# Row sums on VectorE instead of ones-matmuls for the mean squares of an input norm

## The chip, the cores and the metric

The kernel runs on one core of a Trainium2 chip. The metric is the device time of one execution in microseconds; the time before is the median of three runs. Engines are named as in the profile: PE is TensorE's matmuls and PEld its weight loads, DVE is VectorE, ACT is ScalarE, POOL is GpSimd, and SP issues the transfers.

## What is computed

Sixteen sequences of 256 tokens with 256 features go through two layers, each added to its input. Layer 0 is a conditioned transformer block: a root-mean-square norm (the input norm), attention with 16 heads of 16, a residual, a second norm, a gated feed-forward part with 1024 hidden features, a residual. Layer 1 is attention with a key mask, then a norm with a conditioned gain and shift.

```
def _tc_rmsnorm(x, t, gw, gb, bw, bb):
    g = (t @ gw.T + gb)[:, None, :]
    b = (t @ bw.T + bb)[:, None, :]
    inv_rms = rsqrt(mean(x * x, axis=-1, keepdims=True) + EPS)
    return g * x * inv_rms + b
x = x + _attention(_tc_rmsnorm(x, t, g1w, ...), Wq, Wk, Wv, Wo)   # the input norm
x = x + _swiglu(_tc_rmsnorm(x, t, g2w, ...), gate_w, hid_w, out_w)
```

## The kernel before

Everything is held with features on partitions and tokens along the row: `X` has two blocks of 128 features by 256 tokens for each sequence. The work is a software pipeline over steps s0 = -3 to 33. In one step different sequences are in different stages: N (input norm) of sequence s+3, A (query and key projections) of s+2, V and B1 (value projection, scores for the row maxima) of s+1, B2 (scores, exponentials, values) of s, C (division, output projection, second norm) of s-1, C2 and C3 (feed-forward) of s-2 and s-3. Steps 3 to 12 and 19 to 28 are loop bodies of two steps; the first steps are ramps, and the two in which only the norm and the projections exist (-3 and -2) are called `lone`. Stage N of layer 0 exists in the 16 steps -3 to 12.

Each engine has its own in-order program, and each step walks through eight slots g = 0 to 7 in it. What an engine does in which slot is written by hand. A slot of PE holds the scores of two heads for the maxima (`s1ps`, read by DVE's `maxima`), the scores of two heads for the exponentials (`s2ps`, read by ACT), and 24 matmuls of the feed-forward part's first half into a bank F0 to F7 (`swiglu_up`) and 6 of its second half (`swiglu_down`). DVE's `swiglu` frees the F bank after ACT's tanh. The two `work` banks of PSUM are used in turn, in the order that `bank_uses` writes out: in slot 4 F4, in slot 5 `ms`, `sh0` (a transpose of the shifts for the softmax) and F5. So `sh0` takes the bank that F4 leaves.

The mean squares before: POOL squares X into `nrm` (`squares`, slot 2), PE multiplies the squares with a column of 1/256 (`mean_squares`, slot 5: eight weight loads of 128x128, each with a matmul of one column, for each norm). In steps that also hold stage C the second norm's squares, in `dg`, go through eight more in the same bank, so such a step has 16. DVE's `rsqrt` adds EPS to the columns in PSUM into `var`, POOL raises them to -0.5 (`inverse_roots`, into `rstd`), DVE spreads them on a diagonal (`diagonals`, slot 6), and a matmul with ones makes them a row over all partitions (`broadcast_rstd`, "bcN", slot 7). DVE multiplies X with it into `nrm` (`normalize`), ACT applies gain and shift and rounds to `xnh`, and POOL makes the remainder `xnl` (semaphore `n_lo`).

SP's program per step: load the next X (`load_x`), one `rows_in`, then the query and key parts to DRAM once POOL made them (`write_parts`, waits for `q_low` and `k_low`), and the stacked operands back (`read_stack`).

Of the kernel before, what the change touches and what calls it, by code (L numbers as in the profile page):

```python
# [44 lines left out]
P = 128  # L45
B = 16
# [61 lines left out]
def ms_slot(L):  # L108


    if lone(L):
        return None
    if L["N"] == 0 or L["C"] == 0:
        return 5
    return None if L["C"] is None else 6


def bank_uses(L):

    uses = []  # L120
    for g in range(SLOTS):
        if g == 0 and ramp(L):
            uses += ["Q"] * (L["A"] == 0) + ["ms"] * lone(L) + ["K"] * (L["A"] == 0)
        if g == 0 and L["A"] == 1:
            uses.append("Q")
        if g == 1 and L["C"] is not None:
            uses += ["T1a", "T1b"]
        if g == 1 and L["B2"] is not None:
            uses.append("sh1")
        if g == 1 and L["A"] == 0 and not ramp(L):  # L130
            uses.append("Q")
        if g == 2 and L["C"] is not None:
            uses.append("T2")
        if g == 3 and L["V"] is not None and L["C"] == 1:
            uses.append("V")
        if g == 3 and L["C"] is not None:
            uses.append("Wo")
        if g == q_slot(L, 1):
            uses.append("K")
        if g == 1 and L["R"] is not None:  # L140
            uses.append("bcR")
        if g == 3 and L["V"] is not None and L["C"] != 1:
            uses.append("V")
        if g == ms_slot(L):
            uses.append("ms")
        if g == 5 and L["B1"] is not None:
            uses.append("sh0")
        if g == 7 and L["N"] == 0:
            uses.append("bcN")
        if L["C2"] is not None:  # L150
            uses.append(f"F{g}")
        if g == 6 and L["C"] == 0:
            uses.append("bcC")
    return uses
# [93 lines left out]

def build(nc, xT, w0, w_ffn, w_out, w1, condT, cond_w, cond_b, rms_scale, mask, maskT, yT):
    ctx = ExitStack()  # L250
    with ctx:
# [47 lines left out]
        cond = sb("cond", [P, CCH, B], F32)  # L299
        var = sb("var", [P, 4], F32)  # L300
        power = sb("power", [P, 4], F32)
        rstd = sb("rstd", [P, 4], F32)
# [51 lines left out]
        mask_loaded = sem("mask_loaded")  # L354
        sq_n = sem("sq_n")
        sq_c = sem("sq_c")
# [49 lines left out]
        def flat(ap):  # L406
            return ap.rearrange("p a b -> p (a b)")

        block = ctx.enter_context(nc.Block())


        @block.sync
        def _(sp):
# [8 lines left out]
            def load_cond_w(i):  # L422
                sp.dma_start(flat((y, rest, crm)[i][0:DT, :, :]), cond_w[:, 512 * i:512 * (i + 1)])\
                  .then_inc(cond_w_loaded[i], 16)

            load_x(0)
            sp.dma_start(cT[:, 0, :], condT).then_inc(cond_in_loaded, 16)
# [5 lines left out]
            load_cond_w(2)  # L433
            sp.wait_ge(x_loaded, 16)
            load_x(1)
            load_raw(VO_W)
# [36 lines left out]
            def step(st):  # L473
# [12 lines left out]
                n_x, n_a, n_b1, n_b2 = st.n(3), st.n(2), st.n(1), st.n(0)  # L486
                x_before = held(16 * n_x)
                scratch_read = held(48 * (n_a - 1))
                a_split = held(n_a + 1)
# [36 lines left out]
                if L["B2"] is not None:  # L526
                    rows_in(1)
                if L["A"] is not None:
                    for piece in range(3):
# [32 lines left out]
        def _(pe):  # L562
# [186 lines left out]
            def mean_squares(st):  # L749

                bank, full = open_bank(st, "ms")
                jobs = []
                if st.L["N"] == 0:
                    after(pe, sq_n, st.n(3) + 1)
                    jobs.append((nrm[:, :, :], 0))
                if st.L["C"] is not None:
                    after(pe, sq_c, st.n(-1) + 1)
                    jobs.append((dg[:, :, :].rearrange("p (c u) t -> p c (u t)", c=FC), 2))
                for src, col in jobs:
                    for t in range(TC):  # L760
                        for c in range(FC):
                            last = mm(bank[:, col + t:col + t + 1], src[:, c, P * t:P * (t + 1)],  # L762
                                      mean1[:, :], start=c == 0, stop=c == FC - 1, skip_group_check=True)
                last.then_inc(full, 1)
# [30 lines left out]
            def step(st):  # L795
# [16 lines left out]
                for g in range(SLOTS):  # L812
                    if g == 0 and ramp(L):
                        if L["A"] is not None:
                            query_projection(st)
                        if lone(L):
                            mean_squares(st)
                        if L["A"] is not None:
# [74 lines left out]
        def _(dve):  # L893
# [127 lines left out]
            def rsqrt(st):  # L1021

                lo = 0 if st.L["N"] == 0 else 2
                hi = 4 if st.L["C"] is not None else 2
                c = slice(lo, hi)
                bank, free = opened(st, "ms")

                v.tensor_scalar(var[:, c], bank[:, c], EPS, VAR_TOP, ALU.add, ALU.min).then_inc(free, 1)

# [26 lines left out]
            def step(st):  # L1056
# [3 lines left out]
                for g in range(SLOTS):  # L1060
                    if g == 0 and ramp(L):
                        if L["A"] is not None:
                            qk_split(st, "Q", qp, 0, q_high, q_mid)
                        if lone(L):
                            rsqrt(st)
                            diagonals(st)
# [4 lines left out]
                    if g == 2:  # L1071
# [8 lines left out]
                        if L["R"] is not None:  # L1080
                            after(dve, out_stored, 16 * (st.n(-2) - B))
                            normalize(st, "bcR", crm[:, :, :], y[:, :, :])
                    if g == ms_slot(L):
                        rsqrt(st)
# [16 lines left out]
                    if g == 7 and L["N"] == 0:  # L1101
                        n = st.n(3)
                        normalize(st, "bcN", nrm[:, :, :],
                                  X[:, bass.ds(n, 1), :, :].rearrange("p o c t -> p (o c) t"))
# [223 lines left out]
        def _(pool):  # L1328
# [50 lines left out]
            def inverse_roots(st):  # L1379

                c = slice(0 if st.L["N"] == 0 else 2, 4 if st.L["C"] is not None else 2)
                b, k = st.bank("ms")
                after(pool, work_free[b], k + 1)
                p.tensor_tensor(rstd[:, c], var[:, c], power[:, c], ALU.pow).then_inc(rstd_ready, 1)

            def squares(st):
                n = st.n(3)
                after(pool, x_loaded, 16 * (n + 1))
                after(pool, n_lo, n)
                p.tensor_tensor(nrm[:, :, :], xb(n), xb(n), ALU.mult).then_inc(sq_n, 1)  # L1390

# [6 lines left out]
            def step(st):  # L1398
                L = st.L
                for g in range(SLOTS):  # L1400
                    if g == 0 and L["C3"] is not None:
                        h_low_part(st.n(-3), HC - 1)
                    if g == 0 and ramp(L):
                        if lone(L):
                            squares(st)
                            inverse_roots(st)
# [5 lines left out]
                    if g == q_slot(L):  # L1412
                        low_q(st, "Q", qp, 2, q_mid, q_low)
                    if g == 2 and L["N"] == 0 and not lone(L):
                        squares(st)
                    if g == q_slot(L, 1):
# [22 lines left out]
                    if g == 5 and L["R"] is not None:  # L1439
                        n = st.n(-2)  # L1440
                        after(pool, c_affine, 2 * (n + 1))
                        p.tensor_tensor(crm[:, :, :], crm[:, :, :], xb(n - B), ALU.add).then_inc(out_ready, 1)
                    if g == ms_slot(L):
                        inverse_roots(st)
# [79 lines left out]
```

## Time and profile before

| | |
|---|---|
| median of three runs | 972.63 us (972.04 to 974.24) |
| span of the profiled execution | 977.7 us |
| profiled execution outside its span | nothing recorded; the span stands for it |
| PE busy | 925.6 us, 95% |
| DVE, ACT, POOL busy | 576.3 us, 527.9 us, 428.4 us |
| granted TensorE clock, mean | 0.968 |

The span is 5.1 us above the median. Times within the profile are microseconds from the span's start. A granted clock of 1.00 is 2.4 GHz and 0.50 is 1.2 GHz. PE's matmuls overlap in the records (one lasts 0.28 us, the next starts 0.12 us after it), so the cost of a group is read from its start to the start of the next.

### The profile page before, as it was taken

The numbers are of one execution on the slowest core, as the hardware profiler recorded it, in microseconds if no ns is written. First come the engines' busy times: TensorE is split into PE (matmuls) and PEld (weight loads), VectorE is DVE, ScalarE is ACT, GpSimd is POOL, SyncE is SP. The second block draws the span as 40 slices with busy tenths as digits, with TensorE's granted clock in tenths as the row PEclk, the third lists the DMA queues.
The fourth block names the chain that finished last, engine by engine and source line by source line (L and its number), as shares of the span: only waits on it lengthen the run. The fifth ranks groups of instructions, "written<-read, shape, count | busy, mean of one in ns | idle before, by whom it ended". The sixth has DMA issues, their size and how long they took to land.

```text
span 977.7 us, 24519 instructions
## 1 busy us (share of the span) xinstructions
PE 925.6 (95%) x8228; PEld 784.7 (80%) x8228; DVE 576.3 (59%) x1141; ACT 527.9 (54%) x1110; POOL 428.4 (44%) x641
## 2 busy tenths in 40 slices
PE   8788999999999999999999999999998999999984
PEld 6355698898988889889888898898897777777752
DVE  3755556556565565655655666555546666667641
ACT  2346546545465465555654654554555666565652
POOL 2765344433444343434443343443443545454522
PEclk9788899999999999999999999999999999999997
DMA  4754423322233223322332134124234666666611
GB/s 132 181 136 109 93 67 69 84 67 45 65 75 76 65 59 71 86 45 65 75 76 65 45 79 108 34 67 107 53 83 124 156 164 163 169 160 168 167 47 36
DMA packets 89423, 91.31 MB, mean 93 GB/s; under 512 B 7984, under 2 KB 70224, under 8 KB 89360
## 3 DMA queue, kind: packets, MB, share of 16 engines
q1 hardware_dynamic: 89360, 90.50, 38.0%
q8 instruction: 36, 0.59, 0.3%
q14 instruction: 27, 0.22, 0.1%
HBM read 60.30 MB, written 29.36 MB: 92 GB/s over the span
## 4 chain that ended last, share of the span: by engine, by line
PE 84%; DVE 4%; POOL 4%; ACT 3%; issue 3%; DMA 1%; SPq 0%; POOLq 0%; DVEq 0%; ACTq 0%
PE work L567 14%; PE work L568 12%; PE work L569 12%; PE pvps L675 9%; PE s2ps L659 7%; PE s1ps L636 6%; PE work L762 4%; PE work L708 3%; PE acc L567 3%; PE acc L568 3%; PE acc L569 3%; PE s1ps L621 2%; PE work L770 2%; PE work L722 1%; DVE nmax L969 1%
## 5 line engine op out<-in xcount | busy, mean ns | idle before, releaser
L1161 ACT ACTIVATE E<-s2ps 128x512 f32<-128x512 f32 x384 | 215.1, 599 | 197.0 <-PE s2ps L659 128.9
L969 DVE TENSOR_REDUCE nmax<-s1ps 128x2 f32<-128x512 f32 x256 | 163.9, 682 | 26.4 <-PE s1ps L636 26.0
L1049 DVE SCALAR_TENSOR_TENSOR th<-th,work 128x256 f32<-128x256 f32 x128 | 54.0, 422 | 173.8 <-ACT th L1179 173.8
L567 PE MATMUL work<-xch,Gh 128*128 128x256 f32 x512 | 155.3, 303 | 0.0
L1473 POOL TENSOR_TENSOR hl<-hf,hh 128x256 fp32r<-128x256 f32 x128 | 94.8, 741 | 132.3 <-PE acc L569 78.1
L569 PE MATMUL work<-xch,Gl 128*128 128x256 f32 x512 | 147.1, 287 | 0.0
L568 PE MATMUL work<-xcl,Gh 128*128 128x256 f32 x512 | 147.1, 287 | 0.0
L659 PE MATMUL s2ps<-stack 100*128 100x256 bf16 x768 | 128.8, 276 | 2.6 <-ACT E L1161 1.4
L567 PEld LDWEIGHTS work<-xch,Gh 128*128 128x128 f32 x512 | 99.6, 195 | 8.2 <-issue 6.6
L962 DVE TENSOR_REDUCE nmax<-s1ps 128x4 f32<-128x512 f32 x128 | 85.4, 684 | 29.5 <-PE s1ps L621 29.4
L675 PE MATMUL pvps<-E,vaug 128*32 128x256 f32 x1536 | 99.0, 392 | 3.0 <-ACT E L1161 3.0
L568 PEld LDWEIGHTS work<-xcl,Gh 128*128 128x128 f32 x512 | 99.9, 195 | 0.3
L569 PEld LDWEIGHTS work<-xch,Gl 128*128 128x128 f32 x512 | 100.0, 195 | 0.0
L636 PE MATMUL s1ps<-stack 96*128 96x256 bf16 x512 | 82.8, 281 | 8.4 <-DVE nmax L969 7.8
L1179 ACT ACTIVATE th<-work 128x256 f32<-128x256 f32 x128 | 49.0, 383 | 70.1 <-PE work L569 70.1
L1356 POOL TENSOR_TENSOR kp<-rest,kp 128x512 bf16<-128x512 f32 x32 | 37.3, 1166 | 107.4 <-DVE rest L1010 48.6
L567 PE MATMUL work<-xnh,Wh 128*128 128x256 f32 x256 | 79.3, 310 | 2.9 <-DVE on L989 0.9
L1356 POOL TENSOR_TENSOR qp<-rest,qp 128x512 bf16<-128x512 f32 x32 | 37.2, 1163 | 98.4 <-ACT qp L1219 83.3
L659 PEld LDWEIGHTS s2ps<-stack 100*128 100x128 bf16 x768 | 67.6, 99 | 15.4 <-ACT E L1161 3.6
L675 PEld LDWEIGHTS pvps<-E,vaug 128*32 128x32 f32 x1536 | 44.1, 112 | 39.5 <-issue 9.7
L568 PE MATMUL work<-xnl,Wh 128*128 128x256 f32 x256 | 74.0, 289 | 0.0
L569 PE MATMUL work<-xnh,Wl 128*128 128x256 f32 x256 | 73.9, 289 | 0.0
(135 smaller groups left out, 2212.4 us busy)
## 6 DMA issues: line engine op xcount, KB each, us to landing
scr<-qp SPq DMA_DIRECT2D x64, 192.0 KB, 2.3
scr<-kp SPq DMA_DIRECT2D x64, 192.0 KB, 2.3
stack<-scr SPq DMA_DIRECT2D x64, 192.0 KB, 3.1
stack<-scr SPq DMA_DIRECT2D x96, 128.0 KB, 3.3
stack<-scr SPq DMA_DIRECT2D x32, 384.0 KB, 4.6
stack<-scr SPq DMA_DIRECT2D x32, 256.0 KB, 5.2
X<-xT SPq DMA_DIRECT2D x16, 256.0 KB, 4.6
stack<-scr SPq DMA_DIRECT2D x64, 64.0 KB, 3.2
```

The costliest lines, as they stand in the source:

```text
L567: mm(out, lh, rh, start=first, stop=False, skip_group_check=True)
L568: mm(out, lh, rl, start=False, stop=False, skip_group_check=True)
L569: return mm(out, ll, rh, start=False, stop=last, skip_group_check=True)
L636: last = mm(bank[:, T * i:T * (i + 1)], qst[par][0:PARTS, h, P * qh:P * (qh + 1)], kst[par][0:PARTS, h, :], start=st.L["B1"] == 0, stop=Tr ...
L659: last = mm(bank[:, T * i:T * (i + 1)], kst[par][0:ROWS, h, P * kh:P * (kh + 1)], qst[par][0:ROWS, h, :], start=not add_mask, stop=True, s ...
L675: last = mm(pvps[32 * i:32 * (i + 1), T * (j % 2):T * (j % 2 + 1)], v_of[:, kh, h, :], E[:, exp_slot(layer, st.full, h // 2, kh), T * (h % ...
L962: v.tensor_reduce(nmax[:, g // 4, :, 2 * (g % 4):2 * (g % 4) + 2], s1ps[g % 2][:, :].rearrange("p (q h t) -> p q h t", q=2, h=2), AX_X, AL ...
L969: v.tensor_reduce(nmax[:, g // 4, qh, 2 * (g % 4):2 * (g % 4) + 2], s1ps[u % 2][:, :].rearrange("p (h t) -> p h t", h=2), AX_X, ALU.max, n ...
L1049: v.scalar_tensor_tensor(th[:, i % 2, :], th[:, i % 2, :], 1.0, bank[:, 0:T], ALU.add, ALU.mult).then_inc(silu_ready, 1)
L1161: a.activation(E[:, exp_slot(st.L["B2"], st.full, g, kh), :], s2ps[g % 2 if short else u % 2][:, :], ACT.Exp, scale=SCORE_SCALE).then_inc( ...
L1356: p.tensor_tensor(parts[:, lo_at, :, :], rest[:, :, :], parts[:, 1, :, :], ALU.subtract).then_inc(low, 1)
L1473: p.tensor_tensor(hl[:, i % 2, :], hf[:, i % 2, :], hh[:, i % 2, :].bitcast(F32), ALU.subtract).then_inc(h_low, 1)
```

## The change

The input norm's mean squares no longer go over POOL and PE. The host passes x a second time, token-major (`x_rows`: 128 tokens on partitions, two blocks of 256 features). `load_rows` on SP brings one sequence of it per step, into `nrm` (in steps -3 and -2 into `oT`), behind `rows_in(1)` and ahead of `write_parts`; in the first step it is the first transfer of all. `row_means` on DVE makes two `tensor_tensor_reduce` (square, scale by 1/256, sum, start value EPS) and one `tensor_scalar` into `var`. It stands ahead of slot 4's maxima, in `lone` steps in the place of `rsqrt`. POOL's `squares` goes, and PE's `mean_squares` keeps the second norm's eight matmuls alone. The bank `ms` is not used in the steps -3 to 0. Roots, diagonal, matmul with ones and `normalize` stay; `normalize` now waits for X itself.

```diff
@@ -108,11 +108,23 @@
+    if L["C"] is None:
+        return None
+    return 5 if L["N"] == 0 or L["C"] == 0 else 6
+def rows_slot(L):
+    if L["N"] != 0:
+        return None
+    return 0 if lone(L) else 4
+def root_slot(L):
     if lone(L):
-        return None
-    if L["N"] == 0 or L["C"] == 0:
-        return 5
-    return None if L["C"] is None else 6
+        return 0
+    return 5 if L["N"] == 0 or L["C"] == 0 else ms_slot(L)
@@ -120,7 +132,7 @@
         if g == 0 and ramp(L):
-            uses += ["Q"] * (L["A"] == 0) + ["ms"] * lone(L) + ["K"] * (L["A"] == 0)
+            uses += ["Q"] * (L["A"] == 0) + ["K"] * (L["A"] == 0)
         if g == 0 and L["A"] == 1:
@@ -406,6 +420,12 @@
+        def token_rows(st):
+            if st.s0 in (FIRST, FIRST + 1):
+                return oT[:, 2 * (st.s0 - FIRST):2 * (st.s0 - FIRST) + 2, :]
+            return nrm[:, :, :]
         block = ctx.enter_context(nc.Block())
@@ -423,6 +443,17 @@
+            def load_rows(st):
+                n = st.n(3)
+                if st.s0 == FIRST + 2:
+                    sp.wait_ge(n_lo, n)
+                elif st.s0 > FIRST + 2:
+                    after(sp, n_lo, held_rows[0])
+                sp.dma_start(token_rows(st), x_rows[bass.ds(n, 1), :, :, :].rearrange("o p t d -> p (o t) d"))\
+                  .then_inc(rows_loaded, 16)
+            held_rows = [0]
+            load_rows(Step(FIRST))
             load_x(0)
@@ -432,6 +463,7 @@
             sp.wait_ge(x_loaded, 16)
+            load_rows(Step(FIRST + 1))
             load_x(1)
@@ -485,6 +517,7 @@
                 x_before = held(16 * n_x)
+                held_rows[0] = held(n_x)
                 scratch_read = held(48 * (n_a - 1))
@@ -525,6 +558,8 @@
                     rows_in(1)
+                if L["N"] == 0 and st.s0 > FIRST + 1:
+                    load_rows(st)
                 if L["A"] is not None:
@@ -749,18 +784,12 @@
                 bank, full = open_bank(st, "ms")
-                jobs = []
-                if st.L["N"] == 0:
-                    after(pe, sq_n, st.n(3) + 1)
-                    jobs.append((nrm[:, :, :], 0))
-                if st.L["C"] is not None:
-                    after(pe, sq_c, st.n(-1) + 1)
-                    jobs.append((dg[:, :, :].rearrange("p (c u) t -> p c (u t)", c=FC), 2))
-                for src, col in jobs:
-                    for t in range(TC):
-                        for c in range(FC):
-                            last = mm(bank[:, col + t:col + t + 1], src[:, c, P * t:P * (t + 1)],
-                                      mean1[:, :], start=c == 0, stop=c == FC - 1, skip_group_check=True)
+                after(pe, sq_c, st.n(-1) + 1)
+                src = dg[:, :, :].rearrange("p (c u) t -> p c (u t)", c=FC)
+                for t in range(TC):
+                    for c in range(FC):
+                        last = mm(bank[:, 2 + t:3 + t], src[:, c, P * t:P * (t + 1)],
+                                  mean1[:, :], start=c == 0, stop=c == FC - 1, skip_group_check=True)
                 last.then_inc(full, 1)
@@ -813,8 +842,6 @@
                             query_projection(st)
-                        if lone(L):
-                            mean_squares(st)
                         if L["A"] is not None:
@@ -1020,12 +1047,21 @@
-                lo = 0 if st.L["N"] == 0 else 2
-                hi = 4 if st.L["C"] is not None else 2
-                c = slice(lo, hi)
                 bank, free = opened(st, "ms")
-                v.tensor_scalar(var[:, c], bank[:, c], EPS, VAR_TOP, ALU.add, ALU.min).then_inc(free, 1)
+                v.tensor_scalar(var[:, 2:4], bank[:, 2:4], EPS, VAR_TOP, ALU.add, ALU.min).then_inc(free, 1)
+            def row_means(st):
+                n = st.n(3)
+                rows_n = token_rows(st)
+                after(dve, rows_loaded, 16 * (n + 1))
+                for t in range(TC):
+                    v.tensor_tensor_reduce(rows_n[:, t, :], rows_n[:, t, :], rows_n[:, t, :], 1.0 / D, EPS,
+                                           ALU.mult, ALU.add, mean[:, t:t + 1]).then_inc(mean_made, 1)
+                after(dve, mean_made, TC * (n + 1))
+                after(dve, rstd_ready, n)
+                v.tensor_scalar(var[:, 0:2], mean[:, :], VAR_TOP, None, ALU.min).then_inc(var_ready, 1)
@@ -1062,7 +1098,7 @@
                         if lone(L):
-                            rsqrt(st)
+                            row_means(st)
                             diagonals(st)
@@ -1080,6 +1116,8 @@
                             normalize(st, "bcR", crm[:, :, :], y[:, :, :])
+                    if g == rows_slot(L) and not lone(L):
+                        row_means(st)
                     if g == ms_slot(L):
@@ -1100,6 +1138,7 @@
                         n = st.n(3)
+                        after(dve, x_loaded, 16 * (n + 1))
                         normalize(st, "bcN", nrm[:, :, :],
@@ -1379,15 +1418,12 @@
                 c = slice(0 if st.L["N"] == 0 else 2, 4 if st.L["C"] is not None else 2)
-                b, k = st.bank("ms")
-                after(pool, work_free[b], k + 1)
+                if st.L["N"] == 0:
+                    after(pool, var_ready, st.n(3) + 1)
+                if st.L["C"] is not None:
+                    b, k = st.bank("ms")
+                    after(pool, work_free[b], k + 1)
                 p.tensor_tensor(rstd[:, c], var[:, c], power[:, c], ALU.pow).then_inc(rstd_ready, 1)
-            def squares(st):
-                n = st.n(3)
-                after(pool, x_loaded, 16 * (n + 1))
-                after(pool, n_lo, n)
-                p.tensor_tensor(nrm[:, :, :], xb(n), xb(n), ALU.mult).then_inc(sq_n, 1)
@@ -1402,7 +1438,6 @@
                         if lone(L):
-                            squares(st)
                             inverse_roots(st)
@@ -1411,8 +1446,6 @@
                         low_q(st, "Q", qp, 2, q_mid, q_low)
-                    if g == 2 and L["N"] == 0 and not lone(L):
-                        squares(st)
                     if g == q_slot(L, 1):
@@ -1440,7 +1473,7 @@
                         p.tensor_tensor(crm[:, :, :], crm[:, :, :], xb(n - B), ALU.add).then_inc(out_ready, 1)
-                    if g == ms_slot(L):
+                    if g == root_slot(L) and not lone(L):
                         inverse_roots(st)
@@ -1499,6 +1532,7 @@
         "xT": a["x"].transpose(2, 0, 1).reshape(FC, P, B * T),
+        "x_rows": a["x"].reshape(B, TC, P, D).transpose(0, 2, 1, 3),
         "w0": np.stack([by_dim("L0_cond_Wq"), by_dim("L0_cond_Wk"), t("L0_cond_Wv"), t("L0_cond_Wo")]),
```

## Rows read from the trace of the kernel before

**Rows 1.** The page: busy time, share of the span, instructions.
```profile
PE 925.6 (95%) x8228; PEld 784.7 (80%) x8228; DVE 576.3 (59%) x1141; ACT 527.9 (54%) x1110; POOL 428.4 (44%) x641
```

**Rows 2.** PE by stretches: start:end, length, busy (instructions), granted clock, DMA share, GB/s.
```profile
0.00:102.00 102.00, 85.11 (x500) 0.88 0.54 138
151.20:549.80 398.60, 397.65 (x3565) 0.98 0.29 67
577.00:915.00 338.00, 325.44 (x3142) 1.00 0.48 118
```

**Rows 3.** Two steps, all engines: PE, PEld, DVE, ACT, POOL busy, clock, DMA, GB/s.
```profile
232.50:273.10 40.60, 40.51 (x360) 36.23 (x364) 23.92 (x47) 21.92 (x49) 16.55 (x24) 0.96 0.28 66
390.40:429.50 39.10, 39.01 (x360) 34.89 (x364) 23.84 (x47) 21.80 (x49) 16.59 (x24) 1.00 0.29 67
```

**Rows 4.** PE by stretches at the lower clock, columns as in rows 2.
```profile
105.90:112.70 6.80, 6.08 (x28) 0.50 0.27 51
...
181.00:184.60 3.60, 3.60 (x20) 0.54 0.03 8
...
539.40:542.80 3.40, 3.40 (x18) 0.51 0.01 4
```

**Rows 5.** PE's timeline: start, length, line, work; slot 5 of steps 9 and 13.
```profile
417.37 0.95 PE L762 MATMUL work<-mean,nrm 128*128 128x1 f32 x8
418.18 1.03 PE L762 MATMUL work<-mean,dg 128*128 128x1 f32 x8
419.14 0.28 PE L778 MATMUL work<-identb,nparts 128*24 128x128 bf16 x2
...
576.77 0.95 PE L762 MATMUL work<-mean,dg 128*128 128x1 f32 x8
577.66 0.28 PE L778 MATMUL work<-identb,nparts 128*24 128x128 bf16 x2
```

**Rows 6.** DVE's groups by shape: count, busy us, mean ns, idle before.
```profile
L1028 DVE TENSOR_SCALAR var<-work 128x2 f32<-128x2 f32 x24 | 3.8, 157 | 24.8 <-PE work L762 24.4
...
L946 DVE TENSOR_REDUCE uneven<-y 128x1 f32<-128x256 f32 x1 | 0.4, 420 | 0.0
L943 DVE SCALAR_TENSOR_TENSOR y<-y 128x256 f32<-128x256 f32 x1 | 0.4, 414 | 0.0
```

**Rows 7.** DVE's timeline around slot 4 of step 9 (idle before, what ended it).
```profile
412.96 1.28 DVE L969 TENSOR_REDUCE nmax<-s1ps 128x2 f32<-128x512 f32 x2
417.26 0.42 DVE L1049 SCALAR_TENSOR_TENSOR th<-th,work 128x256 f32<-128x256 f32 x1 [3.02 <-ACT th L1179]
417.72 0.42 DVE L1053 SCALAR_TENSOR_TENSOR hf<-th,work 128x256 f32<-128x256 f32 x1
```

**Rows 8.** POOL's timeline: input norm of step 9, and POOL beside row sums.
```profile
393.43 1.29 POOL L1459 TENSOR_TENSOR xnl<-nrm,xnh 128x512 fp32r<-128x512 f32 x1
...
404.10 1.04 POOL L1390 TENSOR_TENSOR nrm<-X 128x512 f32 x1
...
412.51 0.73 POOL L1473 TENSOR_TENSOR hl<-hf,hh 128x256 fp32r<-128x256 f32 x1 [1.63 <-PE acc L569]
```

**Rows 9.** Step -2 on DVE and POOL: a diagonal beside a subtraction.
```profile
22.15 1.38 DVE L1035 TENSOR_TENSOR dg<-ident,rstd 128x256 f32<-128x256 f32 x1 [0.82 <-POOL rstd L1384]
...
22.09 1.16 POOL L1356 TENSOR_TENSOR qp<-rest,qp 128x512 bf16<-128x512 f32 x1
```

**Rows 10.** SP's issues in step 9, and the landing of 256 KB (median, us).
```profile
398.88 0.75 SPq L504 DMA_DIRECT2D stack<-rows  x1
403.55 0.91 SPq L446 DMA_DIRECT2D scr<-qp  x2
...
X<-xT SPq DMA_DIRECT2D x16, 256.0 KB, 4.6
```

**Rows 11.** The chain that ended last, steps -3 and -2: start, us, what.
```profile
7.56 1.81 PE work L762 x8
...
19.64 1.50 PE work L762 x8
```

More of the change, by code:

```diff
@@ L246, in run_steps, with build @@
             layer_1(True)
-def build(nc, xT, w0, w_ffn, w_out, w1, condT, cond_w, cond_b, rms_scale, mask, maskT, yT):
+def build(nc, xT, x_rows, w0, w_ffn, w_out, w1, condT, cond_w, cond_b, rms_scale, mask, maskT, yT):
     ctx = ExitStack()
@@ L300, in build @@
         var = sb("var", [P, 4], F32)
+        mean = sb("mean", [P, TC], F32)
         power = sb("power", [P, 4], F32)
@@ L354, in build @@
         mask_loaded = sem("mask_loaded")
-        sq_n = sem("sq_n")
+        rows_loaded = sem("rows_loaded")
+        mean_made, var_ready = sem("mean_made"), sem("var_ready")
         sq_c = sem("sq_c")
```

## The prediction

> **What bounds the kernel now.** I read the page first: PE is busy 95% of the span, DVE 59%, POOL 44% [rows 1]. Then PE by stretches [rows 2]: between 151.2 and 549.8 us, ten steps of layer 0, PE is busy 397.65 of 398.60 us, and the view of waits names no wait of PE there. Whatever leaves PE's queue in these steps leaves the time, as long as no other engine is made late enough to stop PE. The ramp before is different: 85.11 of 102 us busy, so PE waits for others.
>
> The third view is the table by steps [rows 3]. Steps of layer 0 come in two lengths with the same 360 matmuls: 39.1 us at a granted clock of 1.00 and 40.6 us at 0.96. Looking finer, a long step holds one stretch of about 3.4 us at 0.50, that is 1.2 GHz, with PE fully busy in it [rows 4]. There are five of them in the steps 2 to 12, from the one at 181 to the one at 539.4 (rows 4 show the first and the last), and each begins 0.9 to 1.6 us after the end of a 16-matmul group of mean squares. Six steps with the same group have none. A sixth low stretch, 105.9 to 112.7, follows the same group in step 1. From 577 to 915 us, where each such group has eight matmuls, the clock stays at 1.00 [rows 2].
>
> **What is removed.** In step 9 the input norm's eight matmuls start at 417.37, the second norm's at 418.18, the next work at 419.14: 16 cost 1.77 us. In step 13 eight alone run from 576.77 to 577.66, that is 0.89 [rows 5]. So the removal is worth 1.77 - 0.89 = 0.88 us per step that holds both norms. These are the steps 1 to 12: 12 x 0.88 = **10.6 us** (term A). I count it in full since PE has nothing to wait with in these steps.
>
> **The low stretches** (term B). A step with one is 40.6 - 39.1 = 1.5 us longer [rows 3]; five make 7.5 us. The matmuls that go move one column each, half of a stretch of 1.77 us in which PE's array gets almost nothing to multiply. The bounds: 0 if the group of eight still brings the clock down, 7.5 if all five go. The nearest rows are the groups of eight from 577 on, which stand between the same neighbours (F4 before, `sh0` and scores behind) and were never followed by a low stretch [rows 2]. I take it that they go. The Trainium skill, in "TensorE: Matmul & The Clock Gate" (HAM oscillation), lays a return to the low clock to gaps in which PE sits idle. By that rule the low stretches here, with PE busy ahead of them and in them, have another cause than these matmuls and would stay: the sum would lack the 7.5. The trace disagrees with the rule as to the cause, as PE's busy share in layer 0 is 397.65 of 398.60 us [rows 2].
>
> **What is added on DVE.** Per step two square-and-sum instructions of 128x256 in SBUF and one `tensor_scalar` of two columns. No row shows the first; the nearest are a two-input operation of 128x256 in SBUF at 414 ns and a row sum of 128x256 at 420 ns [rows 6]. From below I set 0.41 us, from above the sum of both, 0.83, if squaring and summing were done one after the other. I take 0.42. The `tensor_scalar` is the 157 ns of [rows 6], now without its PSUM input, and I add 0.1 for the wait for DVE's own sums (estimate: L1053, which waits for L1049's result, starts 0.04 behind it [rows 7]). Together 1.1 us, between 1.0 and 2.0. The Trainium skill, "Vector Engine (DVE) Microarchitecture Reference" (Points that are easy to get wrong), says that an instruction with two fp32 SBUF sources and an accumulator runs at half rate. By that each of the two would take some 0.27 us more (an estimate of 256 further elements at the 0.96 GHz of "VectorE: DVE Perf Modes"), 1.6 us together; the trace before has no such instruction to test it on.
>
> Cover: they stand ahead of slot 4's maxima. Today DVE starts these at 412.96, ends them at 414.24, and idles 3.02 us until ACT's tanh lets L1049 start at 417.26 [rows 7]. POOL's subtraction runs from 412.51 to 413.24 there [rows 8], and two-input work on DVE can be held by POOL: a diagonal of 128x256 took 1.38 us beside a POOL subtraction [rows 9]. That adds up to 0.7 us, the rest of the subtraction. So 1.1 to 2.7 us against 3.02 of cover: hidden. If the cover were gone, every further microsecond would move L1049 and L1053, thus the release of F4's bank, and `sh0` on PE waits for that bank. What is late next: with eight matmuls less, `sh0` follows F4 0.88 us sooner. In step 9 it would start at 418.26, while L1053 ends at 418.14 [rows 5, 7]. It just fits; step 13 has the same spacing today (L778 at 577.66 behind eight matmuls) and PE does not wait there. I price this at nothing, with 0 to 0.3 us per step as bounds.
>
> **POOL** loses 1.04 us of squares per step [rows 8] and isn't the bound in these steps (16.6 of 39.1 us busy, rows 3): nothing. `inverse_roots` in slot 5 waits for the later of two inputs; the second norm's columns come last as now: nothing.
>
> **The transfer.** Per step 256 KB more, waited for by slot 4's row sums, with maxima, `swiglu` and everything else of DVE behind them. `load_rows` waits for `n_lo` of the step before, which is there at 394.7 [rows 8], and stands behind `rows_in` at 398.88 on SP, so it issues near 399.6. Landing takes 4.6 us for this size [rows 10]: 404.2, against 413 when DVE asks. Nine microseconds of cover. Queued behind it on SP is `write_parts`, which today waits for POOL's `qp` until 403.55 [rows 10]; an issue of 0.5 us at 399.6 is past by then. The DMA share of these steps is 0.29 [rows 3]. Nothing.
>
> **The ramp** (term C). In the steps -3 and -2 the group of eight lies on the chain that ended last, 1.81 and 1.50 us, as the clock is low [rows 11]. It is replaced by 1.1 us (up to 2.0) on DVE in each, and the first transfer is now the rows, which puts all others back by an issue of half a microsecond (0.91 for two, rows 10). At worst that is 3.3 - 4.0 - 0.5 = -1.2; at best, if the sums lie wholly beside PE's other work, 3.3 - 0.5 = +2.8. I take +1.0, near the middle. Steps -1 and 0 lose a group of eight, 0.89 each at most, but PE waits in them for others; I take half, 0.9 for both. In step 1 the low stretch of 6.80 us with 6.08 busy [rows 4] costs about half of its busy time if PE is the limit, 3.0, and nothing if DVE's chain is; I take 1.0. C = **2.9 us**, between -1.2 and 2.8 + 1.8 + 3.0 = 7.6.
>
> **Sum.** Against the profiled execution: 977.7 - 10.6 - 7.5 - 2.9 = 956.7. The median is 5.1 us below the span. If all of that were low stretches that the timed runs did not have, B would be 7.5 - 5.1 = 2.4 there; if none, 7.5. I take the middle, 5.0: 972.6 - 10.6 - 5.0 - 2.9 = **954 us**.
>
> **Rivals.**
> 1. The low clock stays or comes elsewhere. For it: six steps show that the group is not sufficient, so the cause is not fully seen. Against it: none behind groups of eight. Then 972.6 - 10.6 - 1.9 = 960 (step 1's share of C gone too). The rule of the Trainium skill cited above ("TensorE: Matmul & The Clock Gate", HAM oscillation) would end here too.
> 2. The new work takes the cover: `sh0` waits for F4's bank, because the row sums reach the upper price or because the bank is just not free. For it: 0.12 us of margin worked out above. Against it: step 13. At 0.3 us per step 12 x 0.3 = 3.6 back: 958; with rivals 1 and 2 at once 964.
> 3. Slower than before: the row sums of 128x256 are far dearer than any row suggests. Beyond the 3.02 us of cover each microsecond costs 12 us over the 12 steps; gain A + B + C is 18.5, so it turns at 3.0 + 1.5 = 4.5 us per step, 2.2 us per instruction, five times the nearest rows. At 2.5 us each: 5.3 per step, (5.3 - 3.0) x 12 = 27.6 lost: 982.
> 4. The change does nothing for the time, as the removed matmuls lay beside other work of PE: against it the start-to-start times of [rows 5]. Then no term but C is left at most: 970 to 973.
>
> **How the numbers follow.** My forecast 0.70, rival 1 0.15, rival 2 (alone or with 1) 0.09, rival 3 0.03, rival 4 0.03. The low end takes the whole of B and more of C: 972.6 - 10.6 - 7.5 - 7.6 = 947; the high end holds rivals 1 and 2 up to 962. Forecast, rivals 1 and 2 are faster, 0.94, with a piece of rival 4: 0.95. Within 0.2% (1.9 us, about what a measurement of this kernel can tell from no change): 0.02. Slower: 0.03.
>
> **What would show it.** PE's L762 with 128 weight loads on `nrm` fewer; step lengths of 38.2 us (39.1 - 0.88), all alike, with a granted clock of 1.00 from 151 to 550 us; no wait of PE in that stretch; the two sums near 0.42 us each in slot 4 with idle time left behind the maxima; `load_rows` landed some 9 us ahead of them; the first `bcN` no later than today. The prediction is wrong if long steps at 0.96 remain, if PE shows waits for L1053 at L778, if DVE waits for the rows, or if the first steps end later than now.

## The result and the profile after

The changed kernel takes 959.61 us (median, 957.49 to 962.74) against 972.63: a ratio of 0.986 with a 95% interval of [0.984, 0.989], 13.0 us faster. Measured a second time beside other kernels it took 956.95 (956.25 to 961.82) against 975.51, a ratio of 0.982 [0.978, 0.986], 18.6 us. The forecast of 954, a ratio of 0.981, lies below the first interval and inside the second. The first number alone would suit rival 1 (960) and rival 2 (958) as well; what decides between them is in the profile.

The profiled execution has a span of 955.9 us and a time of 957.67: 1.8 us lie outside the span. In the executions of the kernel before that were timed later it is 2.2 to 2.3 us, so its profile with 977.7 was an execution of some 980 us, among the slowest of the 46 that were timed beside the experiments (968.7 to 981.3).

The page of the changed kernel answers to [rows 1]: 128 matmuls fewer on PE, 76 instructions more on DVE, 16 fewer on POOL.

```profile
PE 898.0 (94%) x8100; PEld 758.0 (79%) x8100; DVE 592.2 (62%) x1217; ACT 526.8 (55%) x1110; POOL 415.6 (43%) x625
```

PE by stretches, columns as in [rows 2]; the first is steps 2 to 11, the second most of layer 1, the third the end:

```profile
138.30:520.00 381.70, 380.74 (x3478) 1.00 0.33 77
560.00:900.00 340.00, 328.20 (x3175) 1.00 0.50 121
900.00:955.90 55.90, 36.04 (x286) 0.80 0.20 55
```

The first has a clock of 1.00 throughout, where [rows 2] had 0.98 and [rows 4] the low stretches. Two of its steps, all engines, columns as in [rows 3]:

```profile
323.70:361.90 38.20, 38.10 (x350) 33.95 (x349) 24.93 (x53) 21.75 (x49) 15.81 (x23) 1.00 0.33 76
361.90:400.10 38.20, 38.11 (x350) 33.96 (x349) 24.91 (x53) 21.77 (x49) 15.81 (x23) 1.00 0.33 76
```

From one group of the second norm to the next it is 38.22 to 38.25 us from step 2's group up to step 13's, all alike, against 39.1 and 40.6 in [rows 3]. The view of waits names no wait of PE in this stretch. Slot 5 of step 9 on PE, answering to [rows 5]:

```profile
400.14 0.95 PE L791 MATMUL work<-mean,dg 128*128 128x1 f32 x8
401.04 0.28 PE L807 MATMUL work<-identb,nparts 128*24 128x128 bf16 x2
```

DVE in slot 4 of the same step, answering to [rows 7]:

```profile
395.74 0.55 DVE L1060 CUSTOM_DVE_ANT_0 nrm<-nrm 128x256 f32<-128x256 f32 x1
396.22 0.08 DVE L1060 DVE_READ_ACCUMULATOR2_ANT mean<- 128x1 f32 x1
396.22 0.43 DVE L1060 CUSTOM_DVE_ANT_0 nrm<-nrm 128x256 f32<-128x256 f32 x1
396.58 0.08 DVE L1060 DVE_READ_ACCUMULATOR2_ANT mean<- 128x1 f32 x1
396.69 0.17 DVE L1064 TENSOR_SCALAR var<-mean 128x2 f32<-128x2 f32 x1
396.79 1.29 DVE L996 TENSOR_REDUCE nmax<-s1ps 128x2 f32<-128x512 f32 x2
400.03 0.42 DVE L1085 SCALAR_TENSOR_TENSOR th<-th,work 128x256 f32<-128x256 f32 x1 [1.95 <-ACT th L1218]
400.49 0.42 DVE L1089 SCALAR_TENSOR_TENSOR hf<-th,work 128x256 f32<-128x256 f32 x1
```

From 395.74 to 396.79 the new work takes 1.05 us, and the idle time behind the maxima has gone from 3.02 to 1.95. The first sum is 0.55 long instead of 0.43, as POOL's subtraction ends beside it; it is so in each of the steps 3 to 12. All 28 sums in `nrm`, minimum, median and maximum in ns (the long ones stand in the steps 0 and 1, where POOL is busy):

```profile
L1060 DVE CUSTOM_DVE_ANT_0 nrm<-nrm x28: 408/429/1475, 46.1 to 510.9; 128x256 f32<-128x256 f32 x28
```

SP in step 9, and the landing of the rows over all 16, answering to [rows 10]:

```profile
382.64 0.38 SPq L452 DMA_DIRECT2D nrm<-x_rows  x1
386.31 0.91 SPq L478 DMA_DIRECT2D scr<-qp  x2
...
DMA to landing us min/median/max: 2.4/2.6/9.6
```

Landed near 385.2 (2.6 us after the issue), asked for by DVE at 395.74: the rows are there ten microseconds before they are needed.

### The profile page after: what moved, and what is told of

It is laid out like the page before. It is cut to its first block, busy times and chain, and to the rows that moved or that the text cites. A ratio compares the mean times of both kernels' runs of the same rounds, so it can differ in the third digit from the quotient of the medians.

```text
span 955.9 us, 24368 instructions
## 1 busy us (share of the span) xinstructions
PE 898.0 (94%) x8100; PEld 758.0 (79%) x8100; DVE 592.2 (62%) x1217; ACT 526.8 (55%) x1110; POOL 415.6 (43%) x625
## 4 chain that ended last, share of the span: by engine, by line
PE 83%; DVE 4%; POOL 4%; issue 4%; ACT 3%; DMA 1%; SPq 0%; POOLq 0%; DVEq 0%; ACTq 0%
PE work L602 14%; PE work L603 12%; PE work L604 12%; PE pvps L710 9%; PE s2ps L694 7%; PE s1ps L671 6%; PE work L743 3%; PE acc L602 3%; PE acc L603 3%; PE acc L604 3%; PE work L791 3%; PE s1ps L656 2%; PE work L799 2%; PE work L757 1%; DVE rest L1037 1%
## 5 line engine op out<-in xcount | busy, mean ns | idle before, releaser
L602 PE MATMUL work<-xch,Gh 128*128 128x256 f32 x512 | 153.1, 299 | 0.1
L603 PE MATMUL work<-xcl,Gh 128*128 128x256 f32 x512 | 144.9, 283 | 0.0
L604 PE MATMUL work<-xch,Gl 128*128 128x256 f32 x512 | 144.6, 282 | 0.0
L602 PEld LDWEIGHTS work<-xch,Gh 128*128 128x128 f32 x512 | 97.3, 190 | 8.5 <-issue 6.9
L603 PEld LDWEIGHTS work<-xcl,Gh 128*128 128x128 f32 x512 | 97.6, 191 | 0.3
L604 PEld LDWEIGHTS work<-xch,Gl 128*128 128x128 f32 x512 | 97.6, 191 | 0.0
L694 PEld LDWEIGHTS s2ps<-stack 100*128 100x128 bf16 x768 | 67.1, 98 | 15.7 <-ACT E L1200 4.1
```

What stands on the lines that cost most here:

```text
L602: mm(out, lh, rh, start=first, stop=False, skip_group_check=True)
L603: mm(out, lh, rl, start=False, stop=False, skip_group_check=True)
L604: return mm(out, ll, rh, start=False, stop=last, skip_group_check=True)
L694: last = mm(bank[:, T * i:T * (i + 1)], kst[par][0:ROWS, h, P * kh:P * (kh + 1)], qst[par][0:ROWS, h, :], start=not add_mask, stop=True, s ...
```

## The experiments

**The kernel before once more.** No edit.

> The kernel before, unchanged, to see another of its executions. Theory 1 (the low stretches of layer 0 come and go from run to run, and the profile of before was a run with many): steps 2 to 12 again have only the two lengths 39.1 and 40.6 us, but another number of long ones than five, and the span moves with it by 1.5 us each; if the run lies near the median of 972.6 (span near 971), one or none in these steps. Rival (the profiled execution is longer than the timed ones for a reason of its own, and the timed ones have the same five): five long steps again, span 977 to 978, and its own time some 7 us above the other runs.

Measured: 972.90 us (971.46 to 978.10), its profile 969.9 long. PE by stretches, three low ones in the steps 2 to 12:

```profile
176.40:179.90 3.50, 3.50 (x19) 0.54 0.03 8
217.40:220.90 3.50, 3.50 (x20) 0.55 0.03 8
531.40:534.90 3.50, 3.50 (x19) 0.54 0.01 4
```

The other steps there are 39.1 us. So theory 1 holds as to kind, with three instead of the "one or none" that I expected. The two profiles of one kernel differ by 7.8 us: two long steps make 3.0. In step 2 the two are already apart by 4.9 (the group of the second norm at 139.93 and at 135.01), and the setup shows where this begins. The first group of mean squares takes 1.81 us in the one [rows 11] and 1.00 in the other, and POOL's first `stack` row in the chain that ended last stands at 30.17 in the one and at 27.60 in the other.

```profile
6.70 1.00 PE work L762 x8
...
27.60 1.80 POOL stack L1346
```

**Eight narrow matmuls back.**

```diff
                 after(pe, sq_c, st.n(-1) + 1)
                 src = dg[:, :, :].rearrange("p (c u) t -> p c (u t)", c=FC)
+                if st.L["N"] == 0:
+                    for t in range(TC):
+                        for c in range(FC):
+                            mm(bank[:, t:t + 1], src[:, c, P * t:P * (t + 1)], mean1[:, :], ...)
```

> The changed kernel with eight one-column matmuls put back into slot 5 of the steps 1 to 12 (the second norm's squares once more, into columns that nobody reads); row sums and ramp stay as changed. Theory 1 (it is the group of 16 that brings the clock down): steps of 39.1 us, some of 40.6 with a stretch at 0.50 right behind the group; time 10.4 us above the changed kernel plus 1.5 per long step, 970 to 976. Rival (the low stretches had another cause, which the change of layout removed): steps of 39.1 us alone, clock 1.00 from step 2 to 12, 970 us.

Measured: 973.06 us, 0.999 [0.997, 1.001] of the kernel before. PE's timeline in step 5, and the two low stretches that its profile has in the steps 2 to 12:

```profile
252.79 0.95 PE L792 MATMUL work<-mean,dg 128*128 128x1 f32 x8
253.60 1.03 PE L796 MATMUL work<-mean,dg 128*128 128x1 f32 x8
```

```profile
255.80:259.40 3.60, 3.60 (x20) 0.54 0.01 3
296.80:300.20 3.40, 3.40 (x19) 0.52 0.01 4
```

The whole gain is gone with these eight, although row sums, second load and ramp stay as changed, and the low stretches are back, the one in step 1 (102 to 109 us) too.

**Seven wide matmuls in their place.**

```diff
                 src = dg[:, :, :].rearrange("p (c u) t -> p c (u t)", c=FC)
+                if st.L["N"] == 0:
+                    for _ in range(7):
+                        mm(bank[:, T:2 * T], Wh[:, 3, 0, 0:P], oh[:, 0, :], start=True, stop=True, ...)
```

> The changed kernel with seven matmuls of 256 columns in slot 5 of the steps 1 to 12 in the place of the eight that went (stored weights times a tile that is there, into columns that nobody reads): 7 x 0.12 = 0.84 us of PE per step. Theory 1 (few columns bring the clock down, not time): steps of 39.07 us, all alike, clock 1.00 in steps 2 to 12; time 10 us above the changed kernel, 967 to 971. Rival (the length of the step, 39.1 us against 38.2, decides where the low stretches fall): long steps as in the kernel before, up to 40.6 us, 970 to 976.

Measured: 967.96 us (963.82 to 969.77), 0.993 [0.991, 0.996]. PE's timeline of step 9, and the steps 2 to 11:

```profile
367.04 1.00 PE L791 MATMUL work<-oh,Wh 128*128 128x256 f32 x7
367.88 0.95 PE L795 MATMUL work<-mean,dg 128*128 128x1 f32 x8
...
133.00:524.00 391.00, 390.02 (x3557) 1.00 0.31 75
```

Steps of 39.05 us, as long as the fast ones of the kernel before, and not one low stretch. It is not the length of the step: with PE fully busy in both kernels, some 0.8 us ahead of the second norm's eight matmuls (0.81 and 0.84) are followed by low stretches when they hold one-column matmuls and are not when they hold wide ones. The three profiles with 16 narrow ones (two of the kernel before, one here) have a low stretch in ten of 33 steps and each one in step 1; the one with wide ones has none in these twelve steps. The two kernels are 973.06 - 967.96 = 5.1 us apart; 12 x (0.89 - 0.84) = 0.6 of it is length, the other 4.5, step 1's share with it, goes with the low clock. The two profiles say the same: two low stretches of 1.5 us, and 1.4 us in step 1.

**The change without its ramp.** In the steps -3 to 0 the squares, matmuls and `rsqrt` of before, and no row loads:

```diff
+def by_rows(L):
+    return L["N"] == 0 and L["C"] is not None
 def rows_slot(L):
-    if L["N"] != 0:
-        return None
-    return 0 if lone(L) else 4
+    return 4 if by_rows(L) else None
...
-                if L["N"] == 0 and st.s0 > FIRST + 1:
+                if by_rows(L):
                     load_rows(st)
```

> The change in the steps 1 to 12 alone; the steps -3 to 0 take the mean squares from POOL's squares and PE's matmuls as before, and the rows are first loaded in step 1. Theory 1 (the ramp gained what the two profiles show, 5.7 us with step 1's own low stretch in it): group of step 2 at 135 to 138 us instead of 132.5, time 3 to 6 us above the changed kernel. Rival (the ramp's gain was the luck of where the clock rose in one run): no difference that five rounds can tell, 0 to 1 us. Steps of 38.2 us at 1.00 under both.

Measured: 955.30 us (954.92 to 964.52), 0.982 [0.978, 0.986]; group of step 2 at 132.04, against 132.51 in the changed kernel's profile. Theory 1 falls: in the timed runs the new ramp shows no gain.

**The changed kernel once more.** No edit.

> The changed kernel, unchanged, beside the next three. Theory 1 (its steps 1 to 12 hold no low stretch; only ramp and tail vary): steps 2 to 12 of 38.2 us, all alike, clock 1.00 there; median 956 to 961. From the kernel with the ramp as before, 955.3, and the one with the eight narrow matmuls back, level with the kernel before, follows that the ramp's share of the gain is near 0: the group of step 2 at 131 to 134 us. Rival (the change of the ramp costs something): median 3 to 5 us above 955.3 also in five rounds.

Measured: 956.95 us (956.25 to 961.82). Steps of 38.23, clock 1.00 from 134 to 516, group of step 2 at 134.29, 1.8 later than in its first profile. Level with the old ramp within what these runs can tell.

**Row sums three and five times.** The edit is that of three times; five times has 5 for 3, and `range(1, 5)`.

```diff
-                after(dve, mean_made, TC * (n + 1))
+                if st.s0 < 1:
+                    after(dve, mean_made, TC * (n + 1))
+                else:
+                    done = TC * 4 + TC * 3 * (n - 4)
+                    for k in range(1, 3):
+                        after(dve, mean_made, done + TC * k)
+                        for t in range(TC):
+                            v.tensor_tensor_reduce(rows_n[:, t, :], ..., mean2[:, t:t + 1]).then_inc(mean_made, 1)
+                    after(dve, mean_made, done + TC * 3)
```

> The row sums of the steps 1 to 12 made three times (two more pairs in the same place, their sums into a tile that nobody reads). A pair with its wait takes 0.9 us, so 1.8 us more per step against the 1.95 us that DVE idles behind slot 4's maxima. Theory 1 (cover of 1.95 us left): steps of 38.2 us, time as the changed kernel within 3 us. Rival (the bank that F4 leaves is on the edge already): each microsecond of DVE shows on PE, steps of 38.5 us or more, waits of PE for L1089's counterpart ahead of the transpose of shifts, 4 us or more slower.

Measured three times: 957.88 us, beside 956.95 for the changed kernel on the same chip; steps of 38.23. DVE behind the three pairs:

```profile
398.48 1.29 DVE L997 TENSOR_REDUCE nmax<-s1ps 128x2 f32<-128x512 f32 x2
400.09 0.42 DVE L1095 SCALAR_TENSOR_TENSOR th<-th,work 128x256 f32<-128x256 f32 x1 [0.32 <-ACT th L1228]
```

Of the cover 0.32 us are left, and PE doesn't wait.

> The same five times: four more pairs, 3.6 us per step against 1.95 us of cover. Theory 1: 1.65 us per step come through to PE, steps of 39.9 us, 12 x 1.65 = 20 us above the changed kernel, with PE waiting in slot 5 for DVE's release of F4's bank. Rival (PE takes up the delay elsewhere, since only the two banks and not the maxima hold it): less than 8 us.

Measured five times: 989.07 us, 32.1 above the changed kernel, 1.014 [1.010, 1.018] of the kernel before. Steps of 40.95. PE's waits from 138 to 520 us, then PE's timeline and its clock in step 9:

```profile
PE work L808 <- DVE hf L1099: 11.6, 10, 1.2
...
421.60 0.95 PE L792 MATMUL work<-mean,dg 128*128 128x1 f32 x8
423.72 0.28 PE L808 MATMUL work<-identb,nparts 128*24 128x128 bf16 x2 [1.17 <-DVE hf L1099]
...
425.30:428.90 3.60, 3.60 (x20) 0.57 0.01 3
```

The wait is the one that the prediction named, at the bank that F4 leaves. But a step is 2.72 us longer, not 1.17, and the kernel 32 us slower where I expected 20: behind eight narrow matmuls and this wait the clock fell in ten of the eleven steps 2 to 12, from the one at 179 to the one at 547 us. Step 2, where it didn't, took 39.35, the wait alone; the other 1.6 us is what a low stretch cost before. Whether the wait or the eight narrow matmuls ahead of it bring the clock down here, no run separates.

**Squares rounded.** The second norm's and layer 1's squares are rounded to fp32r and multiplied in one pass.

```diff
-                src = dg[:, :, :].rearrange("p (c u) t -> p c (u t)", c=FC)
+                src = ol[:, :, :]
...
-                        last = mm(bank[:, 2 + t:3 + t], src[...], mean1[:, :], ...)
+                        last = mm(bank[:, 2 + 2 * t:4 + 2 * t], src[...], mean_r[:, :], ...)
...
-                        p.tensor_tensor(dg[:, :, :].rearrange("p (c u) t -> p c (u t)", c=FC),
-                                        y[:, :, :], y[:, :, :], ALU.mult).then_inc(sq_c, 1)
+                        p.tensor_tensor(ol[:, :, :], y[:, :, :], y[:, :, :], ALU.mult).then_inc(sq_c, 1)
```

> The changed kernel with the second norm's (and layer 1's) squares rounded to fp32r, in the tile of the attention output's low part, which is free then, and the eight one-column fp32 matmul passes made four fp32r matmuls of two columns. Theory 1 (each pass costs its weight load, 0.11 us): slot 5's group 0.45 instead of 0.89 us, steps 2 to 12 of 37.8 us at 1.00, and, where the group is on the chain in layer 1 too, 32 x 0.45 = 14 us less than the changed kernel, about 945; 5 us less if layer 1 has other limits. Rival (the group is bound by something other than the number of passes): no change.

Measured: 949.64 us (947.48 to 950.10), 0.973 [0.970, 0.977], 7.3 below the changed kernel. Step 9 on PE, and the DVE instruction that frees the bank:

```profile
399.04 0.50 PE L792 MATMUL work<-mean_r,ol 128*128 128x2 f32 x4
399.94 0.28 PE L808 MATMUL work<-identb,nparts 128*24 128x128 bf16 x2 [0.40 <-DVE hf L1090]
...
399.39 0.42 DVE L1090 SCALAR_TENSOR_TENSOR hf<-th,work 128x256 f32<-128x256 f32 x1
```

The group has four matmuls instead of eight, but in layer 0 PE waits 0.40 us for F4's bank, the transpose starts 0.90 us behind the group as it does in the changed kernel (400.14 to 401.04), and the steps stay at 38.2. DVE ends at 399.81 and PE starts 0.13 later; in the changed kernel it is 400.91 and 401.04, the same 0.13. The gain comes from layer 1, where in the steps 21 to 27 a step takes 15.7 to 15.8 us instead of 16.0 to 16.2.

**The transpose of the shifts behind the scores**, with rounded squares and without.

```diff
-                    if g == 5:
-                        if L["B1"] is not None and st.s0 < SPARE:
-                            shift_transpose(st, 0)
...
-                    if g == 5 and L["B1"] is not None and st.s0 >= SPARE:
+                    if g == 5 and L["B1"] is not None:
                         shift_transpose(st, 0)
```

> The kernel with the rounded squares, and the transpose of the shifts moved behind the scores of slot 5 in all steps, as the last steps have it already. Theory 1 (in layer 0 the four matmuls saved are given back because the transpose waits 0.4 us for the bank that F4 leaves): no wait of PE there, steps 2 to 12 of 37.8 instead of 38.2 us at 1.00, 12 x 0.4 = 4.8 us less than with the rounded squares alone, 945. Rival (the shifts, stored later, are late for the scores of the next step, or PE then waits for F5's bank): steps stay at 38.2 us or get longer.

Measured: 947.27 us (945.65 to 949.67), 0.972 [0.968, 0.976]: the fastest kernel here. Steps of 37.90 and no wait of PE in them; the group of four, now followed by scores, runs from 396.52 to 396.89, that is 0.37. Of the 4.0 us that these steps give (12 x 0.33) 2.4 arrive in the median, by runs on two chips; the profile of this kernel also has a low stretch in layer 1 (step 17, 24.99 us against 23.24) that the one before lacks.

> The changed kernel with the transpose of the shifts moved alike, squares in fp32. Theory 1 (with eight matmuls ahead of it the transpose finds its bank free, and its place costs nothing): steps of 38.2 us, time within 2 us of the changed kernel, 955 to 959. Rival (the later shifts cost by themselves): steps longer than 38.2 us.

Measured: 961.44 us (958.64 to 963.92), 0.986 [0.982, 0.990]: I expected 955 to 959. The steps are 38.32, so the place costs 0.1 each, 1.1 us in all. The profile is 6.6 us longer than that of the changed kernel's second run. Another 1.7 of it lies in step 17 (25.25 us against 23.55), where the clock falls behind two waits of PE:

```profile
717.34 0.63 PE L757 MATMUL work<-ident,on 128*128 128x128 f32 x4 [1.02 <-DVE rest L1034]
...
720.12 0.36 PE L602 MATMUL work<-Wh,xnh 128*128 128x256 f32 x1 [1.26 <-DVE crm L1074]
```

```profile
720.40:723.90 3.50, 3.50 (x19) 0.51 0.49 142
```

Most of the rest lies at the end; the last stretch of this kernel, and under it that of the changed kernel's second run, by stretches:

```profile
900.00:961.00 61.00, 41.77 (x331) 0.76 0.22 57
```

```profile
900.00:954.50 54.50, 34.42 (x317) 0.90 0.22 60
```

PE is two thirds busy in both, and the clock is low for longer in the one. Whether the later transpose brings that about, or the low stretch in step 17, or the run did, one profile each can't tell; that all six runs are slower than I expected stays unexplained.

## Why the prediction was right, and where it missed

**What bounds the kernel: right.** In the steps 2 to 12 every kernel here with PE free of waits moves by what its PE queue gains or loses per step.

**Term A: right.** Predicted 0.88 us per step, measured 39.10 - 38.23 = 0.87, so 10.4 instead of 10.6 us over 12 steps.

**Term B: right in kind, its size within the bounds.** No low stretch stands in the steps 2 to 12 of the changed kernel in two profiles, nor with the old ramp, nor with three sums. I set 5.0 us for the timed runs, between 2.4 and 7.5. The three profiles with 16 narrow matmuls hold five, three and two low stretches there, 7.5, 4.5 and 3.0 us; the timed runs of the narrow and the wide matmuls differ by 4.5 for this reason, of which 1.4 is step 1's, so some 3.1 is left for B. So the runs of the kernel before are not all alike, and that can be a part of why the first measurement gave 13.0 us and the second 18.6; but only half of that difference is the kernel before (972.63 and 975.51), the other half is the changed one (959.61 and 956.95). The rule behind rival 1, a return to the low clock by idle gaps (the Trainium skill, "TensorE: Matmul & The Clock Gate", HAM oscillation), disagrees with the traces of the narrow and the wide matmuls: PE is busy in both, 393.02 of 394.00 us and 390.02 of 391.00, and the clock falls in the one. Layer 1 has a case with idle gaps: in all twelve profiles PE waits 1.0 and 1.3 us in step 17, and in four of them (eight narrow matmuls, three sums, both later transposes) 3.4 us at the low clock follow. So the clock fell here behind waits and without them.

**What is added on DVE: right in price and cover.** Predicted 0.42 for a sum and 1.1 in all, measured 0.43 (0.41 to 0.43 in the steps -3 and -2, with POOL idle) and 1.05; predicted 3.02 - 1.1 = 1.9 of idle time left, measured 1.95. The prediction weighed a half rate, which the Trainium skill ("Vector Engine (DVE) Microarchitecture Reference", Points that are easy to get wrong) states for an `S2S2D2_STT` instruction with two SBUF sources that are not bf16. By that a sum would have been some 0.69 us (an estimate, 0.42 and the 0.27 of the prediction). The trace shows no half rate for this instruction, which it names CUSTOM_DVE_ANT_0: 0.42, plus 0.08 for reading the accumulator out, which overlaps the next sum.

**The bank that F4 leaves: named rightly, its margin mis-sized.** I worked out 0.12 us from DVE's end at 418.14 to PE's 418.26. With rounded squares PE wants the bank sooner and waits, and the transpose starts 0.90 us behind the group's start with four matmuls as with eight. So the bank is free only then, there was no margin, and slot 5 was at its limit with the change. What the 0.12 left out is the way from DVE's end to PE's start, 0.13 us in the changed kernel, with rounded squares and with five sums. It cost nothing here because it just fitted, as I had it, but with nothing to spare. What is shown by the kernel with five sums is that this bank, and not the maxima, is how DVE's delay reaches PE.

**The transfer and POOL: right.** Ten microseconds of cover instead of nine.

**Term C: right in step 1, wrong in the ramp ahead of it.** Step 1's low stretch, for which I took 1.0, is gone with the eight matmuls: from the group of step 1 to that of step 2 it is 36.62 and 36.71 us in the two profiles of before and 34.50 and 34.49 in the two of after, 1.2 to 1.3 less beyond term A, and 36.73 again with the eight narrow ones put back behind the new ramp. The step that failed is the ramp's: "I take +1.0" for the steps -3 and -2, and 0.9 for -1 and 0. The kernel with the old ramp is not slower (955.30 against 956.95 and 959.61). The chain of the one profile showed the matmuls on the path at the low clock [rows 11], but the cost of the setup is not the same in each execution. Where the first matmuls run slowly (eight into `acc` in 1.81 and 1.83 us), the `stack` row stands at 30.17 with the old ramp and at 27.90 with the new, and in step 1 slot 5 starts at 102.40 and at 99.80: here the new ramp is ahead. Where they run fast (the eight in 0.99 and 1.01), the row stands at 27.60 and 27.76 with the old and at 27.04 with the new, and slot 5 of step 1 at 97.39 and 97.52 against 98.01: the lead is gone by then. These are one or two profiles each, and how many of the timed runs start which way is not recorded.

The sum for the timed runs becomes 10.4 + 4.5 (B and step 1) + 0 = 14.9 us, between the two measurements of 13.0 and 18.6. The eight narrow matmuls alone, put back, cost 13 and 16 us against the changed kernel's two medians. The forecast took 18.5, which is 3.6 more: 1.9 for the ramp, 1.9 in B and 0.2 in A, less 0.4 that step 1 gave beyond its 1.0. That 18.5 agrees with the second measurement is luck, as is that the first lies on rival 1's 960: no profile of the changed kernel has a low stretch in these steps (rival 1) or a wait of PE (rival 2). Open is the end of the kernel, from 900 us on, where PE is two thirds busy and the spans of one kernel differ by some microseconds with where the clock is low. No edit here aims at it.

## What to carry to other kernels

Where PE has no waits, count its groups from start to start, and take the matmuls of one column first: they cost a weight load each (0.11 us), and a run of them can cost the clock of the work behind them as well. Look for the next wait before moving work: here the margin of one bank decided that eight matmuls could go for their full price and the next four for nothing, until the transpose that needed the bank moved back. A ramp's chain in one profile is one draw; where the clock changes level in it, look at a second execution before its steps are priced.

## What the runs showed of the hardware that was not expected

One group of 16 one-column matmuls (1.77 us, PE busy before and behind) was followed by 3.4 us at 0.50, 1.2 GHz, in five, three and two of eleven steps of three executions; the same group with its first half wide, in none of eleven of one. Eight of them with a wait of 1.17 us behind were followed by such a stretch in ten steps of eleven. Two waits of PE of 1.0 and 1.3 us in step 17 were followed by one in four executions of twelve. A square-and-sum of 128x256 in fp32 is two instructions on DVE, 0.42 and 0.08 us, the next one starting 0.35 behind the first. Beside POOL it took up to 1.48 us. Eight one-column fp32 passes took 0.89 us, four two-column fp32r matmuls in their place 0.37.
